# Decoder half on eight cores: x loaded alone first, own statistics split off, late turns and one transpose moved

**Profile.** How to read it: one execution, slowest core, us unless ns; L and a number is a source line. 1 busy time by engine, 2 the same in 40 slices (tenths; PEclk the granted TensorE clock), 3 DMA queues, 4 the chain that set the end, 5 groups by cost and what they waited for, 6 DMA issues and landing times.

```text
span 49.2 us, 1075 instructions; the slowest of 8 cores (48.6 to 49.2 us)
## 1 busy us (share of the span) xinstructions
PE 43.7 (89%) x391; PEld 37.4 (76%) x391; DVE 25.5 (52%) x84; ACT 26.0 (53%) x89; POOL 6.8 (14%) x24
## 2 busy tenths in 40 slices
PE   1999968999999887998999999999999999999400
PEld 1889938549875765777767789989999999999300
DVE  2003633399941233597870420597288996368430
ACT  0632546479976350009826950269999969540000
POOL 5750472000000040000000021006700000000000
PEclk9999999999999999999999999999999999999999
DMA  0389699999999899999950000000000000000001
GB/s 0 48 277 195 148 263 307 317 290 309 369 319 339 303 359 369 339 299 297 257 174 0 0 0 0 0 7 0 0 0 0 0 0 0 13 0 0 0 0 53
DMA packets 1733, 6.96 MB, mean 141 GB/s; under 512 B 320, under 2 KB 832, under 8 KB 1344
## 3 DMA queue, kind: packets, MB, share of 16 engines
q1 hardware_dynamic: 1440, 6.43, 42.0%
q10 hardware_dynamic: 288, 0.46, 3.9%
HBM read 6.83 MB, written 0.07 MB: 140 GB/s over the span
## 4 chain that ended last, share of the span: by engine, by line
PE 66%; DVE 11%; DMA 7%; ACT 4%; issue 3%; POOL 3%; DVEq 0%; POOLq 0%
PE odd L524 17%; PE even L514 17%; DMA x_in<-x_pack 7%; PE even L376 4%; POOL rstd L272 3%; DVE nmax L723 3%; PE even L469 3%; PE even L461 2%; PE odd L388 2%; PE odd L461 2%; ACT cprobs L605 2%; PE odd L475 2%; PE even L441 1%; PE even L357 1%; PE odd L357 1%
## 5 line engine op out<-in xcount | busy, mean ns | idle before, releaser
L524 PE MATMUL odd<-expert_in,hid 128*128 128x128 f32 x72 | 9.4, 280 | 0.0
L524 PEld LDWEIGHTS odd<-expert_in,hid 128*128 128x128 f32 x72 | 8.7, 191 | 0.2 <-ACT hid L641 0.2
L641 ACT ACTIVATE hid<-even,ffn_in 128x128 f32<-128x128 f32 x24 | 6.5, 380 | 1.2 <-PE even L514 1.2
L514 PE MATMUL even<-x3T,expert_in 128*128 128x128 f32 x48 | 6.4, 277 | 0.0
L514 PEld LDWEIGHTS even<-x3T,expert_in 128*128 128x128 f32 x48 | 5.8, 192 | 0.0
L317 PE MATMUL odd<-zeros 128*128 128x128 bf16 x43 | 4.9, 279 | 1.0 <-DVE zeros L656 1.0
L272 POOL TENSOR_TENSOR rstd<-var_eps,minus_half 128x1 f32<-128x1 f32 (+1 forms) x3 | 1.9, 637 | 23.2 <-ACT squares L557 20.8
L317 PEld LDWEIGHTS odd<-zeros 128*128 128x128 bf16 x43 | 4.1, 130 | 1.3 <-DVE zeros L656 1.0
L641 ACT ACTIVATE hid<-pre,ffn_in 128x128 f32<-128x128 f32 x12 | 3.6, 392 | 0.8 <-DVE pre L767 0.8
L803 DVE SCALAR_TENSOR_TENSOR acc<-odd,mix,acc 128x128 f32<-128x128 f32 x8 | 2.8, 351 | 1.9 <-PE odd L524 1.8
L605 ACT ACTIVATE cprobs<-even,shift 128x512 f32<-128x512 f32 x2 | 1.4, 684 | 4.0 <-DVE shift L727 4.0
(11 more groups left out here) (188 smaller groups left out, 78.5 us busy)
## 6 DMA issues: line engine op xcount, KB each, us to landing
expert_in<-expert_w SPq DMA_DIRECT2D x3, 1536.0 KB, 16.4
down_b_in<-down_b SPq DMA_DIRECT2D x1, 576.0 KB, 21.5
crows<-ctx_rows SPq DMA_DIRECT2D x1, 416.0 KB, 8.0
cT<-ctxT SPq DMA_DIRECT2D x1, 400.5 KB, 7.3
cross_in<-cross_pack ACTq DMA_DIRECT2D x1, 257.5 KB, 5.7
key_in<-key_pack ACTq DMA_DIRECT2D x1, 194.0 KB, 3.9
x_in<-x_pack SPq DMA_DIRECT2D x1, 128.0 KB, 3.7
wv_in<-w_v SPq DMA_DIRECT2D x1, 64.0 KB, 4.5
```

Of the source, the lines that this page charges most:

```text
L514: last = mm(up_bank[e % 4][:, i * P:(i + 1) * P], up_in(e, i), x3cT[:] if e < UNSCALED else x3T[:], start=True, stop=True)
L524: last = mm(b, hid[:, e % 4, i, :], down_in(e, i), start=(i == 0), stop=(e < E and i == IT - 1))
L641: a.activation(hid[:, e % 4, i, :], pre[:, e, i, :] if e < UNSCALED else up_bank[e % 4][:, i * P:(i + 1) * P], ACT.Gelu, bias=ff("up_b")[: ...
```

**Starting point.**

- time, median of 3 runs: 50.81 us (50.72 to 50.97)
- the profiled execution's own time: 51.02 us
- its span on the slowest core (core 5): 49.2 us (cores 48.6 to 49.2)
- busy share of the span: PE 89%, PEld 76%, DVE 52%, ACT 53%, POOL 14%
- TensorE's granted clock: full in every slice of the span
- chain that ended last: PE 66%, DVE 11%, DMA 7%, ACT 4%, issue 3%, POOL 3%
- DMA, issue to landing: x_pack 128 KB 3.7 us; key_pack 194 KB 3.9 us; cross_pack 257.5 KB 5.7 us; ctxT 400.5 KB 7.3 us

**Task.**

```python
x = x + _L0_attn_ref(_layernorm(x), w_qkv, w_out, head_scales)      # 8 heads of 16, causal, 256 tokens
x = x + _L0_xattn_ref(_layernorm(x), ctx_512, ctx_512, Wq, bq, Wk, bk, Wv, bv)   # one head, 1601 rows of 64
x = x + _L0_ffn_ref(_layernorm(x), gate_w, bias, up_w, up_b, down_w, down_b, sw_up, sb_up, sw_down, sb_down)

# _L0_attn_ref
scores = einsum('bhqd,bhkd->bhqk', q, k) / sqrt(hd), causal mask
scores = scores + head_scales * q_proj[..., :, None] * k_proj[..., None, :]   # q_proj, k_proj: first 3 of 16 by +-1/sqrt(3)
out = softmax(scores) @ v @ w_out

# _L0_xattn_ref
q, k, v = query @ Wq + bq, key @ Wk + bk, value @ Wv + bv
out = softmax(q @ k.T) @ v

# _L0_ffn_ref: 8 experts of 512, the top 2 by sigmoid, and a shared one
w = top-2 of sigmoid(x @ gate_w + bias), scaled to sum 1
combined = sum_e w[:, e] * 0.1 * (gelu(x @ up_w[e] + up_b[e]) @ down_w[e] + down_b[e])
shared = 0.1 * (gelu(x @ sw_up + sb_up) @ sw_down + sb_down)
out = (shared + combined) / (max|shared + combined| + 1e-6)
```

**Patch.** x is loaded by the first DMA of the sync queue and key_pack by its second; before, ScalarE's queue started key_pack at the same time as x. ScalarE first makes a small copy from a tile of zeros and one of the causal mask, and issues cross_pack between the two. VectorE takes the own block's statistics through to its variance before those of the other block, GpSimd takes two roots of one column in place of one of two, and the own block is normalised straight from the input; the centred copy `x0` is written later, after the copies of k, and its matmul stands ahead of the seventh head's turn. The matmuls of zeros ahead of the first transposes go from 18 to 9 and from 3 to 0. The value bias of the cross attention is no longer centred by a matmul and a copy of its own; `bv` is broadcast into the two matmuls that add it. `rden_wide` is made before the last copy of turned probabilities on VectorE. The shifts of the cross attention take a `scalar_tensor_tensor` and a `tensor_tensor` where they took a `tensor_tensor` and a `tensor_scalar` with two columns as operands. The turns 2 and 3 of the cross probabilities stand ahead of the early sums. The transpose of the last root stands after the first of the four matmuls of expert 1, where it stood after the fourth.

```diff
--- before.py
+++ after.py
@@ -49,7 +49,7 @@
 MASKED = -1.0e30
 UNSCALED = 3
 
-FILL_START, FILL_LOAD, FILL_X, FILL_RAW, FILL_ROW, FILL_QX, FILL_EXP, FILL_COPY = 10, 18, 3, 6, 6, 6, 8, 2
+FILL_START, FILL_LOAD, FILL_RAW, FILL_ROW, FILL_QX, FILL_EXP, FILL_COPY = 10, 9, 6, 6, 6, 8, 2
 
 X_PACK = [("x_own", C), ("x_other", C)]
 KEY_PACK = [("wkT", C), ("dirs", C), ("hs", 1), ("seen", 1), ("head_mask", 2), ("wq", C)]
@@ -120,8 +120,8 @@
         masks = sb("masks", [P, T], BF16)
         causal = sb("causal", [P, T], BF16)
         zeros = sb("zeros", [P, P], BF16)
-        ones = sb("ones", [1, P])
-        minus_half, inv_e = sb("minus_half", [P, 2]), sb("inv_e", [P, E])
+        table = sb("table", [P, 1])
+        minus_half, inv_e = sb("minus_half", [P, 1]), sb("inv_e", [P, E])
 
         centre = sb("centre", [P, W])
         geo, wkg = sb("geo", [P, C]), sb("wkg", [P, C])
@@ -141,7 +141,7 @@
         den1, rden, rden_wide = sb("den1", [P, H]), sb("rden", [P, H]), sb("rden_wide", [P, C])
         rdenT, oT = sb("rdenT", [P, P]), sb("oT", [P, P])
 
-        wout, wv2, bv = sb("wout", [P, W]), sb("wv2", [P, W]), sb("bv", [1, W])
+        wout, wv2 = sb("wout", [P, W]), sb("wv2", [P, W])
 
         w2, bq2 = sb("w2", [P, P + 1]), sb("bq2", [P, P + 1])
         x1cT = sb("x1cT", [P, P])
@@ -171,7 +171,7 @@
         dve_chain, pool_chain = sem("dve_chain"), sem("pool_chain")
         zeros_ready, ident_ready, causal_ready = sem("zeros_ready"), sem("ident_ready"), sem("causal_ready")
         v_cleared, centre_ready, consts_ready = sem("v_cleared"), sem("centre_ready"), sem("consts_ready")
-        ones_ready, seen_ready, geo_ready = sem("ones_ready"), sem("seen_ready"), sem("geo_ready")
+        seen_ready, geo_ready = sem("seen_ready"), sem("geo_ready")
         wkg_filled, wkg_ready = sem("wkg_filled"), sem("wkg_ready")
         var_ready, rstd_ready, centred = sem("var_ready"), sem("rstd_ready"), sem("centred")
         own_normed, other_normed, xn_turned = sem("own_normed"), sem("other_normed"), sem("xn_turned")
@@ -211,7 +211,7 @@
 
         turn_bank = [bank(0), bank(2), bank(3), bank(6), bank(0)]
         wout_bank, w2_bank, bq2_bank = bank(1)[:, 0:W], bank(1)[:, W:W + P + 1], bank(1)[:, 2 * W:2 * W + P + 1]
-        wv_bank, bv_bank = bank(4)[:, W:2 * W], bank(4)[0:1, 2 * W:3 * W]
+        wv_bank = bank(4)[:, W:2 * W]
         rden_bank = bank(2)[:, 0:P]
         x1cT_bank, x1_bank = bank(4)[:, 0:P], bank(7)[:, 0:W]
 
@@ -239,6 +239,7 @@
         @block.sync
         def _(sp):
             sp.dma_start(x_in[:], x_pack).then_inc(x_loaded, 16)
+            sp.dma_start(key_in[:], key_pack).then_inc(key_loaded, 16)
             sp.dma_start(wv_in[:], w_v).then_inc(wv_loaded, 16)
             sp.dma_start(cT[:], ctxT).then_inc(cT_loaded, 16)
             sp.dma_start(crows[:].rearrange("p j d -> p (j d)"), ctx_rows).then_inc(crows_loaded, 16)
@@ -266,11 +267,10 @@
 
             g = nc.gpsimd
 
-            def rstd_of(columns, ready):
-
-                pool.wait_ge(var_ready, ready)
-                g.tensor_tensor(rstd[:, columns], var_eps[:, columns], minus_half[:, 0:columns.stop - columns.start],
-                                ALU.pow).then_inc(rstd_ready, 1)
+            def rstd_of(n):
+
+                pool.wait_ge(var_ready, n + 1)
+                g.tensor_tensor(rstd[:, n:n + 1], var_eps[:, n:n + 1], minus_half[:], ALU.pow).then_inc(rstd_ready, 1)
 
             def diagonal(t, op, fill):
 
@@ -287,7 +287,8 @@
             link(g.memset(minus_half[:], -0.5))
             g.memset(v[:], 0.0).then_inc(v_cleared, 1)
             pool.wait_ge(v_cleared, 1)
-            rstd_of(slice(0, 2), 1)
+            rstd_of(0)
+            rstd_of(1)
             g.tensor_copy(x0[:, 0:1], mean_var[:, 0, 0:1]).then_inc(x0_ready, 1)
             link(g.memset(centre[:], -1.0 / C))
             link(diagonal(centre[:, 1:V], ALU.not_equal, 1.0 - 1.0 / C))
@@ -300,8 +301,8 @@
                    allow_small_or_imprecise_dtypes=True).then_inc(consts_ready, 1)
             pool.wait_ge(consts_ready, 1)
 
-            rstd_of(slice(2, 3), 2)
-            rstd_of(slice(3, 4), 3)
+            rstd_of(2)
+            rstd_of(3)
 
             pool.wait_ge(z_ready, 1)
             g.tensor_tensor(sig[:], inv_e[:], z[:], ALU.pow).then_inc(ez_ready, 1)
@@ -332,10 +333,9 @@
             mm(bank(4)[:, 0:C], kf("wkT"), ident[:], start=True, stop=False)
             pe.wait_ge(geo_ready, 1)
             mm(bank(4)[:, 0:C], kf("wkT"), geo[:], start=False, stop=True).then_inc(wkg_filled, 1)
-            pe.wait_ge(seen_ready, 1)
+            pe.wait_ge(seen_ready, 2)
             for b in range(4):
                 mm(bank(b)[:, P:T], identb[:], masks[:, P:T], start=False, stop=False)
-            fill(FILL_X, 7)
             pe.wait_ge(own_normed, 1)
             tr(bank(6)[:, 0:P], xn[:, 0, :], ident[:]).then_inc(xn_turned, 1)
             pe.wait_ge(other_normed, 1)
@@ -361,7 +361,6 @@
             for n in range(GROUPS):
                 score_head(n)
             pe.wait_ge(q_ready, 2)
-            pe.wait_ge(seen_ready, 2)
             for b in (4, 5, 6):
                 mask(b)
             pe.wait_ge(v_ready, 1)
@@ -403,11 +402,9 @@
             turn_head(4)
             mm(wv_bank, cf("wvT2"), centre[:], start=True, stop=True)
             turn_head(5)
-            mm(bv_bank, cf("bv"), centre[:], start=True, stop=True)
+            pe.wait_ge(x0_ready, 2)
+            mm(x1cT_bank, x0[:, 1:V], ident[:], start=True, stop=False)
             turn_head(6)
-            pe.wait_ge(centred, 1)
-            pe.wait_ge(x0_ready, 1)
-            mm(x1cT_bank, x0[:, 1:V], ident[:], start=True, stop=False)
             pe.wait_ge(probsT_ready[0], 1)
             turn_head(7)
             pe.wait_ge(probsT_ready[1], 1)
@@ -450,10 +447,10 @@
             step(2)
 
 
-            pe.wait_ge(ones_ready, 1)
+            value_bias = cf("bv").to_broadcast([P, P])
             mm(x2cT_bank, ident[:], x1cT[:], start=True, stop=False)
-            mm(x2cT_bank, bv[:, 1:V], ones[:], start=False, stop=False)
-            mm(x1_bank, ones[:], bv[:], start=False, stop=False, skip_group_check=True)
+            mm(x2cT_bank, centre[:, 1:V], value_bias, start=False, stop=False)
+            mm(x1_bank, value_bias, centre[:], start=False, stop=False, skip_group_check=True)
 
             def turn_run(n):
                 for at, j in enumerate(range(*TURNS[n])):
@@ -486,11 +483,11 @@
             pe.wait_ge(cprobs_ready, 2)
             turn_run(1)
             fill(FILL_COPY, 6, 256, start=False)
-            sum_run(0, early_bank, (0, 1), ())
             pe.wait_ge(cprobs_ready, 3)
             turn_run(2)
+            turn_run(3)
+            sum_run(0, early_bank, (0, 1), ())
             sum_run(1, early_bank, (), (6, 7)).then_inc(mixed_filled, 1)
-            turn_run(3)
             pe.wait_ge(crden_ready, 1)
             for n in range(2):
                 last = tr(crden_bank[:, n * P:(n + 1) * P], crden[:, n:n + 1].to_broadcast([P, P]), ident[:])
@@ -513,6 +510,9 @@
                 for i in range(IT):
                     last = mm(up_bank[e % 4][:, i * P:(i + 1) * P], up_in(e, i),
                               x3cT[:] if e < UNSCALED else x3T[:], start=True, stop=True)
+                    if e == 1 and i == 0:
+                        pe.wait_ge(rstd_ready, 4)
+                        tr(rstd3_bank, rstd[:, 3:4].to_broadcast([P, P]), ident[:]).then_inc(rstd_turned, 1)
                 last.then_inc(up_filled, 1)
 
             def down(e):
@@ -531,8 +531,6 @@
 
             up(0)
             up(1)
-            pe.wait_ge(rstd_ready, 3)
-            tr(rstd3_bank, rstd[:, 3:4].to_broadcast([P, P]), ident[:]).then_inc(rstd_turned, 1)
             up(2)
             pe.wait_ge(ffn_loaded, 16)
             pe.wait_ge(x3T_ready, 1)
@@ -557,17 +555,19 @@
                 a.activation(squares[:], x1_bank[:, 1:W], ACT.Square, accum_out=var_eps[:, n:n + 1]
                              ).then_inc(var_ready, 1)
 
-            act.dma_start(key_in[:], key_pack).then_inc(key_loaded, 16)
+
+            act.wait_ge(zeros_ready, 1)
+            copy(table[:], zeros[:, 0:1])
             act.dma_start(cross_in[:], cross_pack).then_inc(cross_loaded, 16)
+            act.wait_ge(causal_ready, 1)
+            copy(masks[:, 0:P], causal[:, 0:P]).then_inc(seen_ready, 1)
             act.wait_ge(key_loaded, 16)
             copy(geo[:], kf("dirs"), scale=kf("hs")).then_inc(geo_ready, 1)
             copy(masks[:, P:T], kf("seen").to_broadcast([P, P])).then_inc(seen_ready, 1)
-            act.wait_ge(causal_ready, 1)
-            copy(masks[:, 0:P], causal[:, 0:P]).then_inc(seen_ready, 1)
             act.wait_ge(wkg_filled, 1)
             copy(wkg[:], bank(4)[:, 0:C], scale=1.0 / math.sqrt(D)).then_inc(wkg_ready, 1)
-            act.wait_ge(centred, 2)
-            act.wait_ge(rstd_ready, 1)
+            act.wait_ge(centred, 1)
```

(43 more changed lines are left out.)

**Outcome.** The kernel now needs 4.9% more time.

| | before | changed kernel |
|---|---|---|
| time, median | 50.89 us (50.72 to 51.04) | 53.42 us (53.30 to 53.49) |
| ratio, 95% interval | 1 | 1.0492 (1.0455 to 1.0530) |
| spans of the eight cores | 48.6 to 49.2 us | 47.4 to 51.7 us |

A forecast was written before the change was run, and what follows sets the result against it. The span was taken as one chain from the load of x to the last expert, TensorE's for 66%, so cuts come off nearly whole: 0.9 + 0.25 + 0.05 + 0.3 + 0.4 = 1.9 us, giving 48.9 us, range 48.1 to 50.0.

The forecast's parts named there:

- The step of the sum that failed: key_pack: Head: key_pack, behind x on one queue, lands at about its old time or 0.3 us earlier; the head gains 0.9 us.
- the cut of the zeros: Head, ahead of the first transposes: no term in the sum; a clock drop without zeros appears only as a risk.
- The early part of the step: Head: x, first on one queue, is expected at about 3.3 us in place of 4.4.
- The strongest way to the other side: Head: key_pack lands over 2 us later, or TensorE's clock drops in the idle stretch; 51.2 us, chance of slower 0.04.
- the stage with the dropped bias matmul: Middle: the bias matmul of 0.31 us leaves the turns, the slot partly bounded by the exponentials; a gain of 0.25 us.
- that of the shifts: Middle, shifts of the cross attention: a gain under 0.1 us, entered in the sum as 0.05.
- that of the late turns: Late turns: with them ahead of the early sums, the transposes of the reciprocals become the limit; a gain of 0.3 us.
- that of the experts: Experts: last root turned at 29.9, scaled products start 0.6 us earlier; 0.45 of stall can go, 0.4 us taken.
- The head's gain: Head: earlier x and own statistics, then key_pack as the limit; a gain of 0.9 us.

**Why the prediction was wrong.**

**The main cause.** The change moved key_pack, the second load that the head of the kernel needs, to the second place of the sync queue, and so made cross_pack, first read at 10 us or later, the first load of ScalarE's queue. It is issued 0.2 us ahead of key_pack and shares the DMA engines with it. key_pack's first reader started at 4.65 to 6.82 us instead of 3.83 to 4.64, and the slowest core its first scores at 11.58 us instead of 8.95. With that one load moved in the kernel before, and nothing else, the time was 52.9 us against 50.88: 2.0 us of the 2.5 that the whole change cost (50.89 to 53.42). With cross_pack put behind key_pack on one queue the changed kernel took 50.69 us, and with both loads where they were 50.70. The Trainium skill, "DMA: Bandwidth & Descriptors", section "Queues, rings and completion order", says that each DMA engine takes turns between the queues that have work, a packet at a time. The trace agrees that the two queues share the engines, but not that the shares were even on the slowest core: from 2.5 to 3.5 us ScalarE's queue moved 86 packets (0.16 MB) there and the sync queue 15 (0.02 MB). By 4.0 us 354 KB had moved (the rates from 1.5 to 4.0 us, 49, 242, 264, 102 and 51 GB/s for half a microsecond each), more than the 322 KB of x_pack and key_pack together, but cross_pack's 257.5 KB landed at about 6.0 us and key_pack only at 6.8. That cross_pack's place causes the delay is shown by the runs; that the stretch of low rates from 3.0 to 5.0 us adds to it is seen in this trace, but no run takes it apart.

**The second half of the cost is pace, and it was missing from the sum.** TensorE starts at the low one of its two paces: each matmul of zeros at the start takes 0.114 us, against 0.055 later. The ratio of 2 is that of 1.2 to 2.4 GHz. The changed kernel makes 9 of them ahead of its wait for key_pack where the one before made 18. Then it waited up to 2.9 us, and seven of eight cores ran their first transposes at the low pace; the slowest core kept it until 13.6 us. With 30 zeros in place of 9, and key_pack just as late, every core was at the full pace by its first scores, and the time fell from 53.42 to 51.12 us. So of the 3.55 us between the changed kernel and the same with loads and zeros of before (49.87 us), 2.3 go to the pace and 1.25 to the late load itself. The two are not independent. With timely loads the short zeros cost 0.8 us (50.70 against 49.87); with late ones the 18 zeros of before recover only 0.7 (52.72): in a profiled execution of that kernel three cores hadn't risen by their first transpose, and three more had risen, waited 1.3 to 1.8 us for key_pack, and ran at a granted clock of 0.50 from 8.0 to 11.4 us. The Trainium skill, "TensorE: Matmul & The Clock Gate", Part 1, puts it so: "the default state is throttled, and activity releases the throttle"; the first zeros of every run here agree.

**The step of the sum that failed: key_pack.** The prediction said that key_pack, behind x on one queue, would land at about its old time or 0.3 us earlier, and built 0.9 us of gain on it. Instead key_pack was read up to 2.2 us later on the slowest core (6.82 against 4.64), and together with the low pace the gain up to the first scores turned into a loss of 2.6 us. The prediction reasoned about what the sync queue gained and not about what ScalarE's queue would then carry first. The profile of before had both facts needed: cross_pack's 257.5 KB, and its place behind key_pack on ScalarE's queue. The sum also put the cut of the zeros, from 18 to 9 and from 3 to none, at nothing; it cost 0.8 us even with timely loads. The early part of the step was sound: x_pack was read at 3.04 to 3.83 us, against a forecast of 3.3.

**The strongest way to the other side was named and priced too low.** It was key_pack over 2 us late, or a clock that drops in the stretch without zeros, at 51.2 us; slower had a chance of 0.04. key_pack came 2.2 us late on the slowest core and TensorE ran at its low pace there, though in that execution it had not dropped but not yet risen; with both together the time was 53.42. The low pace can't be read from the profile's clock column, which stood at 1.00; durations of equal matmuls show it.

**What held.** Behind the first scores the forecast was a gain of 1.0 us, and on the core that was at the full pace from its first transpose it was 0.84: 0.15 in the stage with the dropped bias matmul and the earlier sums of heads (0.25 forecast), 0.07 in that of the shifts (0.05), 0.20 in that of the late turns (0.3), 0.42 in that of the experts, with the transpose inside expert 1 (0.4). These are differences between two cores of two traces, and no run takes one of these edits by itself. With loads and zeros of before, the change as a whole is 1.0 us faster than the kernel before: 49.87 us against 50.90, a ratio of 0.9798 (0.9743 to 0.9852). The head's gain appears too where key_pack is early: with cross_pack behind it on one queue, the quickest core started its first scores at 7.32 us, against 8.30 for that core before.

**Left open.** Whether cross_pack behind key_pack together with zeros of 18 or more keeps all cores at the full pace wasn't tried. With cross_pack there and 9 zeros, seven cores had spans of 46.7 to 47.4 us, where no core before was under 48.6; they suggest that this is where the change's own idea pays; that is argued, not shown. Nor is it settled why the sync queue moved so little beside ScalarE's on the slowest core, and why loads went nearly silent for a while, as told below.

**What to carry to other kernels.**

When a load changes its queue, ask what becomes first on the queue that it left: both queues use the same DMA engines, and here the load that wasn't urgent landed ahead of the urgent one. Zeros that keep TensorE busy ahead of a wait are sized by the latest landing over all cores. Cutting them has a price of its own: with loads in time and a wait of 0.3 us at most, 9 zeros in place of 18 still left a core at the low pace until 9.9 us, and one such core sets the time. A gain of 1.0 us from the other steps together was hidden by one line of the same change, so loads are tried apart from the rest.

**What the hardware showed that I had not expected.**

- **The low pace of the start doesn't show in the clock column.** The granted clock of core 6 of the changed kernel is 1.00 in the stretch in which a product takes 0.43 us of the chain instead of 0.22, and in that of the slow zeros. The trace has no clock record ahead of the first rise, and the column shows 1.00 there: the first record, of the full clock, is at 13.6 us on core 6, at 4.6 on core 3 and at 9.2 on core 4, where the durations change too (on core 3 it falls into the wait). In the kernel before it is at 3.7 to 6.3 us, so the full clock in every slice of its page holds only from there. A fall behind the first rise does show: 0.50 from 8.0 to 11.4 us with the zeros of before and the late load. These rows, of the changed kernel's core 6, have start:end, length, busy us and count of PE, PEld, DVE, ACT and POOL, granted clock, DMA share (the packets' times added up, over those of 16 engines, which can pass 1) and GB/s:

```profile
1.50:2.00 0.50, 0.50 (x7) 0.47 (x5) 0.00 (x0) 0.50 (x1) 0.50 (x3) 1.00 0.34 49
2.00:2.50 0.50, 0.50 (x6) 0.34 (x4) 0.00 (x0) 0.42 (x3) 0.35 (x2) 1.00 0.91 242
2.50:3.00 0.50, 0.50 (x5) 0.38 (x4) 0.00 (x0) 0.00 (x0) 0.38 (x3) 1.00 1.53 264
3.00:3.50 0.50, 0.50 (x7) 0.50 (x6) 0.43 (x2) 0.00 (x0) 0.21 (x1) 1.00 1.86 102
3.50:4.00 0.50, 0.50 (x6) 0.28 (x3) 0.43 (x4) 0.00 (x0) 0.11 (x1) 1.00 0.63 51
4.00:4.50 0.50, 0.05 (x1) 0.00 (x0) 0.47 (x4) 0.00 (x0) 0.50 (x2) 1.00 0.04 11
4.50:5.00 0.50, 0.00 (x0) 0.00 (x0) 0.32 (x2) 0.00 (x0) 0.50 (x2) 1.00 0.44 100
...
7.00:8.00 1.00, 1.00 (x5) 0.94 (x6) 0.00 (x0) 0.42 (x2) 0.00 (x0) 1.00 0.93 318
```

- **Loads stall together early on.** The same rows show 11 to 102 GB/s from 3.0 to 5.0 us with several loads outstanding, against 318 later, and in that stretch the sync queue needed 1.90 us to issue one small load (26 KB) that took 0.43 to 0.69 on the other cores. Nearly every core of these runs, the kernel before among them, has at least one half microsecond at under 100 GB/s between 3.5 and 6 us. In the kernel before, x_pack and key_pack mostly landed ahead of it or at its edge; in the changed one key_pack mostly landed behind it. What makes the dip stays open.
- **Equal programs differ in when they reach the full pace.** Cores 3 and 4 of the changed kernel had the same zeros and the same wait of 0.71 us, and one was at the full pace by its first transpose (0.28 us), while the other was still at the low one (0.42). That was worth 1.4 us of span.
